# Splitting one more probability tile, on VectorE, and padding a matmul operand to 128 rows

## The diff under test

The sixth tile (`t == 5`) is no longer multiplied whole. VectorE copies it to its high half and subtracts for the low half, in its own order between the row maxima of steps 3 and 4; TensorE multiplies both halves, as for the other split tiles. The counts of the semaphores follow. Rows 64 to 127 of the query weights' low half are set to zero once, by GpSimd, and the query product reads all 128 rows.

```diff
-        WHOLE = (5, TT - 1)
+        WHOLE = (TT - 1,)
+        BY_VECTOR = 5
...
+        def by_vector(k):
+            return k % TT == BY_VECTOR
+
+        def lows_before(k):
+            return split_before(k) - k // TT - (k % TT > BY_VECTOR)
...
+            pool.memset(raw(wqk_hl[1][LQ:]), 0.0).then_inc(pool_k0, 1)
+            pool.wait_ge(pool_k0, 5)
...
             for k in range(STEPS0):
-                if not whole(k):
+                if not whole(k) and not by_vector(k):
                     low0(k)
...
-                    ins = pe.matmul(dst, wqk_hl[1][0:LQ, k, 2 * (p % 2) + j, :], cq[0:LQ, b, :], start=False, stop=True)
+                    ins = pe.matmul(dst, wqk_hl[1][:, k, 2 * (p % 2) + j, :], cq[:, b, :], start=False, stop=True)
...
                     i = split_before(k)
-                    pe.wait_ge(pool_l0, i + 1)
+                    if by_vector(k):
+                        pe.wait_ge(dve_split0, SPLIT0 + 2 * (p + 1))
+                    else:
+                        pe.wait_ge(pool_l0, lows_before(k) + 1)
                     pe.matmul(ps[:, Y, :], keys, p_hi[i % 4][0:n], start=t == 0, stop=False)
...
-                    if 0 < k <= STEPS0 and not whole(k - 1):
+                    if 0 < k <= STEPS0 and not whole(k - 1) and not by_vector(k - 1):
                         high0(k - 1)
...
+            def split0(k):
+
+                i = split_before(k)
+                dve.wait_ge(act_e, k + 1)
+                if i >= 4:
+                    dve.wait_ge(pe_av0, SPLIT_TILES[i - 4] + 1)
+                dve.tensor_copy(p_hi[i % 4], p_f[k % RING0]).then_inc(dve_split0, 1)
+                dve.wait_ge(dve_split0, SPLIT0 + 2 * (k // TT) + 1)
+                low(p_lo[i % 4], p_f[k % RING0], p_hi[i % 4]).then_inc(dve_split0, 1)
...
                 for s in range(STEPS0 + 1):
+                    if by_vector(s + 1):
+                        split0(s + 1)
                     if s < STEPS0:
                         for n in range(quarters_until(s - 1) if s else 8, quarters_until(s)):
                             max_quarter(n)
```

More of the change, by code:

```diff
@@ L509, in xattn_ffn_kernel @@
         dve_dn = sem("dve_dn")
-        S0, PT0, PP0, AV0, U0_, Z0, DN0, Y0, Q0, X0, KV0, YP0 = 2, 2, STEPS + 1, 3, 2, 2, 4, 1, 1, 16, 1, 2 * QT
+        dve_split0 = dve_dn
+        SPLIT0 = 4
+        S0, PT0, PP0, AV0, U0_, Z0, DN0, Y0, Q0, X0, KV0, YP0 = 2, 2, STEPS + 1, 3, 2, 2, SPLIT0 + 2 * ALL_PAIRS, 1, 1, 16, 1, 2 * QT
         LN_PER_B = 3
@@ L872, in low0 @@
                 i = split_before(k)
-                pool.wait_ge(act_h0, i + 1)
+                pool.wait_ge(act_h0, lows_before(k) + 1)
                 pool.tensor_tensor(p_lo[i % 4], p_f[k % RING0], raw(p_hi[i % 4]), ALU.subtract).then_inc(pool_l0, 1)
@@ L913, in _ @@
             for k in range(STEPS0):
-                if not whole(k):
+                if not whole(k) and not by_vector(k):
                     low0(k)
                 for n in placed(ROOT_AT, k):
-                    pool.wait_ge(pool_l0, split_before(k + 1))
+                    pool.wait_ge(pool_l0, lows_before(k + 1))
                     root_of_variance(n)
-            pool.wait_ge(pool_l0, len(SPLIT_TILES))
+            pool.wait_ge(pool_l0, lows_before(STEPS0))
             bias(0)
@@ L1807, in exps0 @@
                 if last >= 0 and not whole(last):
-                    act.wait_ge(pool_l0, split_before(last) + 1)
+                    if by_vector(last):
+                        act.wait_ge(dve_split0, SPLIT0 + 2 * (last // TT + 1))
+                    else:
+                        act.wait_ge(pool_l0, lows_before(last) + 1)
                 act.activation(p_f[k % RING0][0:n], ps[0:n, T[k % 2], :], ACT.Exp).then_inc(act_e, 1)
@@ L2165, in _ @@
             dve.wait_ge(pool_const, CONSTS)
-            dve.sem_inc(dve_dn, DN0)
+            dve.sem_inc(dve_dn, SPLIT0)
             def low(dst, src, hi):
```

## What the kernel has to compute

```python
C_q = Q @ Wq_d                                   # Q: layer norm of x, 4 x 256 x 512; Wq_d: 512 x 64
C_kv = K @ Wkv_d                                 # K: 4 x 1601 x 512; Wkv_d: 512 x 32
CqWqk = (C_q @ W_qk).reshape(b, n, H, LKV)       # H = 16 heads, LKV = 32
scores = jnp.einsum('bnhl,bkl->bhnk', CqWqk, C_kv) / jnp.sqrt(LKV)
attn = jax.nn.softmax(scores, axis=-1)
V_up = (C_kv @ Wv_u).reshape(b, nkv, H, HD)
out = jnp.einsum('bhnk,bkhd->bnhd', attn, V_up)
```

## The kernel as it stood

| what | value |
|---|---|
| median of 3 runs | 3651.46 us |
| profiled execution: its time, its span | 3653.72 us, 3652.0 us |
| 100 to 600 us, TensorE busy | 495.31 of 500 us, granted clock 1.00 |
| 100 to 600 us, VectorE, ScalarE, GpSimd busy | 319.42, 430.32, 411.04 us |
| L1221, the whole product: records | 128 (two each), 592 ns median, until 606 us |
| L2188, VectorE, 128x512 inside SBUF, 100 to 700 us | x10 at mean 1258 ns, x8 (other source, later) at 634 ns |

### Its profile

How to read it: one execution, slowest core, us unless ns; L and a number is a source line. 1 busy time by engine, 2 the same in 40 slices (tenths; PEclk the granted TensorE clock), 3 DMA queues, 4 the chain that set the end, 5 groups by cost and what they waited for, 6 DMA issues and landing times.

```text
span 3652.0 us, 76955 instructions
## 1 busy us (share of the span) xinstructions
PE 3548.9 (97%) x24448; PEld 3219.3 (88%) x24448; DVE 2448.8 (67%) x5020; ACT 2155.7 (59%) x5205; POOL 1491.3 (41%) x1942
## 2 busy tenths in 40 slices
PE   7999998899999999999999999999999999989995
PEld 5777775799999999999999999999999999978995
DVE  5666674577667677776667777677677776765555
ACT  4888886355555565555556555555555555545773
POOL 4788787422222242222234222223422222265555
PEclk8999999999999999999999999999999999999998
DMA  9691000200100120001012100101210010126887
GB/s 353 250 330 36 15 23 12 88 29 29 34 29 29 43 92 30 29 30 33 29 35 89 41 29 29 34 29 35 86 44 29 29 34 29 52 87 242 279 282 253
DMA packets 99003, 302.01 MB, mean 83 GB/s; under 512 B 12064, under 2 KB 12064, under 8 KB 98080
## 3 DMA queue, kind: packets, MB, share of 16 engines
q1 hardware_dynamic: 93728, 283.29, 22.9%
q0 software_dynamic: 5120, 16.78, 1.4%
HBM read 233.97 MB, written 100.14 MB: 91 GB/s over the span
## 4 chain that ended last, share of the span: by engine, by line
PE 93%; DVE 2%; POOL 2%; ACT 1%; issue 1%; DMA 1%; POOLq 0%; ACTq 0%; DVEq 0%; SPq 0%
PE ps L1104 65%; PE ps L1455 10%; PE ps L1226 2%; PE ps L1207 2%; PE ps L1186 2%; PE ps L1227 2%; PE ps L1221 1%; PE ps L1250 1%; PE ps L1566 1%; PE ps L1364 1%; PE ps L1581 1%; PE ps L1710 1%; PE ps L1240 1%; POOL arena_r L874 1%; DVE arena_f L2243 1%
## 5 line engine op out<-in xcount | busy, mean ns | idle before, releaser
L1104 PE MATMUL ps<-arena_r 128*128 128x256 f32 (+3 forms) x17364 | 2687.9, 308 | 6.4 <-DVE arena_r L2169 3.3
L1104 PEld LDWEIGHTS ps<-arena_r 128*128 128x128 f32 (+1 forms) x17364 | 2359.0, 188 | 146.4 <-issue 7.9
L2169 DVE TENSOR_TENSOR arena_r<-ps,arena_r 128x512 fp32r<-128x512 f32 (+4 forms) x1524 | 795.0, 530 | 508.0 <-ACT arena_r L1768 505.8
L1768 ACT ACTIVATE arena_r<-ps 128x512 fp32r<-128x512 f32 (+6 forms) x1600 | 729.5, 475 | 646.8 <-PE ps L1455 349.4
L2217 DVE CUSTOM_DVE_ANT_0 arena_f<-ps,arena_f 128x801 f32<-128x801 f32 (+1 forms) x512 | 523.0, 1021 | 133.5 <-PE ps L1104 107.5
L844 POOL CAST arena_r<-arena_f 128x512 fp32r<-128x512 f32 x194 | 119.8, 618 | 1046.1 <-PE ps L1104 883.2
L1455 PE MATMUL ps<-arena_f 128*128 128x128 f32 (+1 forms) x3328 | 501.6, 273 | 7.4 <-DVE arena_r L2169 5.6
L1902 ACT ACTIVATE arena_f<-arena_f 128x1601 f32<-128x1601 f32 x256 | 417.5, 1632 | 114.2 <-DVE arena_f L2221 113.6
L1768 ACT ACTIVATE arena_r<-arena_f 128x512 fp32r<-128x512 f32 (+1 forms) x741 | 383.6, 540 | 45.4 <-DVE arena_f L2754 38.2
L1455 PEld LDWEIGHTS ps<-arena_f 128*128 128x128 f32 (+1 forms) x3328 | 384.7, 140 | 10.7 <-DVE arena_r L2169 7.4
L2243 DVE TENSOR_REDUCE arena_f<-ps 128x1 f32<-128x800 f32 (+1 forms) x256 | 252.1, 990 | 157.3 <-PE ps L1186 154.2
(11 more groups left out here) (191 smaller groups left out, 3112.0 us busy)
## 6 DMA issues: line engine op xcount, KB each, us to landing
xs_d<-arena_f SPq DMA_DIRECT2D x33, 1024.0 KB, 13.8
arena_f<-in_wq SPq DMA_DIRECT2D x66, 512.0 KB, 3.6
arena_f<-in_wo SPq DMA_DIRECT2D x64, 512.0 KB, 3.6
spare<-in_ctx_t SPq DMA_DIRECT2D x32, 800.5 KB, 7.6
arena_f<-in_wg SPq DMA_DIRECT2D x32, 512.0 KB, 4.9
arena_f<-in_wd SPq DMA_DIRECT2D x32, 512.0 KB, 3.8
arena_f<-in_wu SPq DMA_DIRECT2D x31, 512.0 KB, 6.0
arena_f<-xs_d SPq DMA_DIRECT2D x31, 512.0 KB, 4.1
```

The costliest lines, as they stand in the source:

```text
L1104: ins = pe.matmul(dst, left[a], right[c], start=start and n == 0, stop=stop and n == len(parts) - 1)
L1768: return act.activation(dst, src, ACT.Copy, **kw)
L2169: return dve.tensor_tensor(dst, src, raw(hi), ALU.subtract)
```

## Expected

TensorE, 99% busy, was taken to bound layer 0's attention. Per pair, 0.9 us won against 1.3 us lost gave plus 0.4 us, about 12 us in all: 3662 us, range 3628 to 3678 us.

## Timing with the edit

New time over old: 1.004, so close to no change.

The kernel after takes 3667.49 us (median of 7, 3661.34 to 3668.63) against 3652.06 us (median of 7, the three of the table above among them, 3649.74 to 3654.32): ratio 1.004, 95% interval 1.0029 to 1.0051. It is slower by some 15 us. The profiled execution's span went from 3652.0 to 3666.3 us. Of these 14.3 us, layer 0's attention has 12.2 (its last output products end at 621.14 us, before at 608.97), the feed-forward stage behind it 4.6 (59.49 against 54.87 us), and the second layer gives 2.5 back.

A forecast was written before the change was run, and what follows sets the result against it.

The forecast's parts named there:

- its sum: Layer 0's attention, each pair: 1.3 us lost to waits against 0.9 us won on TensorE, plus 0.4 us, about 12 us.
- The length of the split: VectorE's copy and subtraction for the sixth tile, between two row maxima: 2.4 us, against room for 1.46 us.
- 0.95 us at the sixth tile: TensorE's wait at the sixth tile for VectorE's split, estimated at 2.4 us with room for 1.46: 0.95 us.
- 0.35 at the queries: Row maximum behind the split delays the outputs' division, whose bank the queries need: another 0.35 us.
- The rival way to the other side: VectorE's split fits GpSimd's 0.69 us gap and just behind, in 1.25 us; 0.75 us a pair kept, 3628 us; faster 0.36.
- The queries were put at 0.5 us a pair: Four query products on TensorE at full rows: 1.15 us falls to 0.65 us, so 0.5 us goes.
- The sixth tile was put at 0.40 us: On TensorE, a split pair of products replaces the 1.02 us single-precision product: about 0.40 us goes.

## Afterwards

### Why the prediction was right

The forecast was slower, at a chance of 0.44, and 3662 us (by its sum 0.4 us a pair, about 12 us); it is 3667.49 us, 15 us slower. The direction and the mechanism held: VectorE's split comes too late for TensorE and costs more than TensorE is spared. That the sizes agree is in part luck, as the third point says.

- **The main cause.** VectorE's split of the sixth tile is ready too late, and what stands behind it on VectorE is late too. With the split alone the kernel took 3676.00 us, 24 us more than before; with the zero-filled operand alone 3637.92 us, 14 us less. The change is the sum of a loss and a smaller gain, and with both the gain is partly hidden (3667.49 us), since in the pairs that also make the next batch's keys TensorE waits for VectorE just where its queries became shorter. Moving the same split one step forward in VectorE's order, ahead of a row maximum, gave 3636.14 us with a split as long as before (2.16 us against 2.12, medians): the place alone costs 31 us.
- **The length of the split.** Forecast at 2.4 us, with a wait for GpSimd; in a typical pair it is 2.13 us from the copy's start (0.43 for the copy, 1.67 for the subtraction). With GpSimd's subtraction of the next tile left out, the same subtraction took 0.69 us and the kernel 3639.46 us. So about 1 us of the split is the wait for GpSimd, and without it the split was in time; that run also takes 32 subtractions off GpSimd, so not all it gained need come from the split. The Trainium skill (SBUF — State Buffer, SBUF: two separate sides) states that VectorE operations with two SBUF inputs and GpSimd operations that read SBUF take turns on one shared port pair, whole instructions at a time; the trace agrees, 0.69 us without the neighbour and 1.67 with it.
- **The waits.** Forecast: 0.95 us at the sixth tile and 0.35 at the queries, so 1.3 us lost against 0.9 won in every pair. Measured in a typical pair with keys: 0.59 us of idle TensorE at the sixth tile and 0.32 us before the queries' weight load. Not forecast was a third, 0.36 us at the first product of the next batch's keys: the queries' bank is handed over by VectorE, which was busy without a gap for 7.3 us by then. So the net is not the same 0.4 us in every pair: the nine pairs with 512 new keys lose 0.53 us each against before (19.91 against 19.38 us, medians), the ten plain pairs gain 0.20 (15.52 against 15.72), and four pairs in which, or right before which, VectorE also does a layer norm lose 5.2 us together (68.79 against 63.56), one of them 2.4 us, with 1.50 us for the copy and 1.64 for the subtraction. Attention's 12.2 us in the profile match the forecast sum of about 12 only as the total of these.
- **The rival way to the other side** was that both operations fit into GpSimd's pause of 0.69 us and just behind it, for 3628 us. VectorE was at a row maximum nearly until the pause's end: the copy began 0.11 us before it (407.48 against 407.59 us), GpSimd's next subtraction was issued during the copy, and VectorE's had to let it through. Where the split was in time, the kernel took 3636.14 and 3639.46 us and not 3628.
- **What TensorE saves** was mis-sized. The queries were put at 0.5 us a pair and give 0.76 on the chain of work that ended last (1.47 us to 0.71, the next product included), but not in every pair: 14 us in all, where 32 times 0.5 us would be 16. The sixth tile was put at 0.40 us; the chain bears that out (0.86 us for the single-precision product, twice 0.23 or a little more for the halves), but little of it reaches the time: with the split one step earlier, where the tile is ready when wanted, the kernel took 3636.14 us against 3637.92 for the zero-filled operand alone, 2 us and within the runs' spread, where 13 were to be had (attention alone ended 4.2 us earlier). The trace shows why: with the split ahead of them, two row maxima and the division come later, and the first query product stood at 0.39 us on the chain instead of 0.12; in pairs with keys the hand-over of the queries' bank through ScalarE and VectorE was the wait. Other ways to do that split, or to reorder VectorE's work behind it, were not tried.
- **What stays open.** 4.6 of the 14.3 us by which the profiled execution is longer lie in the feed-forward stage, which the change does not touch. There the granted clock averaged 0.90, before 0.97; with the split alone it was 0.97 and the stage as long as before, with the zero-filled operand alone 0.90 and 4.3 us longer. It does not look like the profiled execution alone: over the whole span the clock averaged 0.987 to 0.988 in all seven executions of the kernel after, and 0.988 to 0.991 in ten of the kernel before; where in the span the others lost it is not on record. What in the change brings the lower clock on is not settled.

### What to carry to other kernels

Giving an engine with spare time a piece of the bottleneck's work helps only if the piece is ready when wanted and nothing behind it in that engine's order is wanted soon: read the engine's order at that place, not its busy share (VectorE had 36% to spare). Count for such a piece the wait for GpSimd if both work inside SBUF: 1.67 us here for an operation of 0.69. When two changes come together, time each alone; here the one that cost 24 us hid one that gains 14.

### What the hardware showed that was not expected

Each switch between products over 64 and over 128 rows adds about one weight load to the chain of work that ended last: 0.31 us for each of the three switched query products against 0.12 us, and 0.19 us more for the next product behind; the weight loads take 0.18 to 0.19 us. Products over 96 rows between products over 128 show no such addition (two of them, of 512 and 288 columns, have 0.37 to 0.38 us on the chain, and the next product of 512 columns 0.23).

The granted clock fell to 0.50, that is from 2.4 to 1.2 GHz, at 616 us in the kernel after, at the end of the attention, and rose again near 630 us in the feed-forward stage, with one more fall behind that (0.57 from 640 to 644 us); two single-precision products that take 1.02 us together took 1.91. TensorE had before that waited 0.5 us for each of GpSimd's last subtractions, one every 1.23 us. With the padding alone the same happened at 586 us. In the kernel before, TensorE waited there in the same way (0.50 to 0.51 us, one every 1.23 us) and the clock stayed at 1.00; it fell later and for less time, to 0.80 and 0.77 in the rows from 636 to 644 us. The rows of the last products, after and then before (clock third from the end):

```profile
616.00:620.00 4.00, 3.22 (x8) 1.54 (x7) 0.00 (x0) 0.60 (x1) 4.00 (x2) 0.52 0.00 0
...
604.00:608.00 4.00, 2.41 (x7) 1.09 (x8) 0.00 (x0) 0.60 (x1) 3.92 (x4) 1.00 0.00 0
```
